# Attention in steps of one group of four heads, and an expert layer that opens with three units ahead of its gates

### What is the reference?

```python
x = x + _L0_xattn_ref(ctx_1024, _layernorm(x), conv_w, conv_b, 256, 256, 4)  # rows moved, one convolution
# L0_ffn, on _layernorm(x): 8 experts, top 2, softmax of the two logits
    a = xin @ W[e]
    b = xin @ V[e]
    y = a * (b * jax.nn.sigmoid(b)) @ W_out[e]
    out = out.at[tok].add(y * w)
# L1_xattn, q = _layernorm(x), k = v = context, 16 heads of 8
    attn = jax.nn.softmax(jnp.einsum('bhqd,bhkd->bhqk', qh, kh) * scale, axis=-1)
    out = jnp.einsum('bhqk,bhkd->bhqd', attn, vh)
    return out @ Wo.T + bo
# L1_ffn, on _layernorm(x): 160 experts, top 8 of sigmoid, and a shared expert
    h1 = jax.nn.silu(jnp.einsum('th,eih->eti', x, w_gate))
    routed = jnp.einsum('eti,ehi->th', h1 * combine.T[:, :, None], w_down)
```

### Which lines change?

Opening: units 0, 1 and 2 of the first expert layer make b and a ahead of the turned gates (before: unit 0 and b of unit 1, with a of unit 1 behind the turn); the keys' copies on ScalarE come earlier, GpSimd splits the keys and the late parameters later, and 14 products whose results are never read are put ahead of the first turn of rows. Ends: the last four units go by halves, so that the first half's accumulator is complete two units early, and its residual and norm run between the last products; more unread products stand in TensorE's waits. Attention: 8 steps of one group of four heads, each with its four tiles' scores, maxima, turn and heads; the scores of the next step and the second batch's queries stand among the heads of this one, and the second half's norm among the first steps. In the last layer, turns and gates come 2 to 3 products earlier, and two more pairs of units take three upward products where four stood.

```diff
-WEIGH0 = {2: (0,), 3: (1,), 4: (2,), 5: (3,), 6: (4,), 7: (5,), 8: (6, 7), 9: (8,), 10: (9,), 11: (10,), 12: (11,),
-          13: (12,), 14: (13,)}
+FIRST_WEIGHED = 3
+WEIGH0 = {3: (0,), 4: (1,), 5: (2,), 6: (3, 4), 7: (5,), 8: (6, 7), 9: (8,), 10: (9,), 11: (10,), 12: (11,), 13: (12,),
+          14: (13,)}
...
-LEAD1, CATCH_UP = 7, range(2, 10)
+LEAD1, CATCH_UP = 7, (*range(2, 10), 33, 34)
...
-ODD_AT, COMB_AT, GATES_AT, SHARED_AT = 5, 9, 11, 13
+ODD_AT, COMB_AT, GATES_AT, SHARED_AT, HIGH_AT = 6, 7, 8, 10, 10
...
-        nmax_pad = sb("nmax_pad", [P, 2, P])
         exps = gate1[0:C, :, :, :].rearrange("p a n e -> p (a n e)")[:, 0:NE * HALF].rearrange("p (i q) -> p i q", i=NE)
+        nmax_pad = gate1[:, :, :, :].rearrange("p a n e -> p (a n e)")[:, NE * HALF:NE * HALF + 2 * 4 * P]\
+            .rearrange("p (i t c) -> p i t c", i=2, t=NT // B)
...
+        def unit0(u):
+
+            if u < UNITS0 - 4:
+                return divmod(u, 2)
+            half, e = divmod(u - (UNITS0 - 4), 2)
+            return E0 - 2 + e, half
...
-            ln_std(2, 0, NT)
-            full_then_high(1, 1)
-
...
+            ln_std(2, 0, NT)
+            full_then_high(1, 1)
...
+            act.wait_ge(l0_down, UNITS0 - 2)
+            act.activation(yT[:, 0:HALF], acc[0], ACT.Copy).then_inc(yT_ready[0], 1)
+            act.preload_act_table(ACT.Sqrt)
+            ln_std_half(2, 0)
...
-            act.wait_ge(l0_down, UNITS0 - 1)
-            act.activation(yT[:, 0:HALF], acc[0], ACT.Copy).then_inc(yT_ready[0], 1)
-
-            act.preload_act_table(ACT.Sqrt)
-            ln_std_half(2, 0)
...
+            act.wait_ge(l0_down, UNITS0)
+            act.activation(yT[:, HALF:2 * HALF], acc[1], ACT.Copy).then_inc(yT_ready[1], 1)
...
-            def maxima(g):
-                act.wait_ge(nmaxT_psum, NT // B)
-                act.activation(q_stack[STACK:P, g, 0:T], bank[0][STACK:P, :], ACT.Copy).then_inc(q_max_ready[0], 1)
-
-            maxima(0)
-            maxima(1)
-            for i in range(B * H):
-                if i in (2, 4):
-                    maxima(1 + i // 2)
...
+            def head_exp(i):
                 act.wait_ge(scoresT_ready, i + 1)
                 wait(act, pv_done, i // HG - 1)
                 act.activation(exps[:, i % NE, :], bank[head_bank(i)][0:C, :], ACT.Exp, scale=SCALE).then_inc(exp_done, 1)
...
+            def maxima(g):
+                act.wait_ge(nmaxT_psum, g + 1)
+                act.activation(q_stack[STACK:P, g, 0:T], bank[0][STACK:P, :], ACT.Copy).then_inc(q_max_ready[0], 1)
+
+            def copy_group(n):
+                act.wait_ge(pv_done, n + 1)
+                wait(act, pv_turned, n - 1)
+                act.activation(pv_sb[:, n % 2, :], bank[values_bank(n)], ACT.Copy).then_inc(pv_copied, 1)
+
+            maxima(0)
+            ln_std_half(2, 1)
+            act.preload_act_table(ACT.Exp)
+            for i in range(0, 4):
...
+                head_exp(i)
+            query1(0)
+            head_exp(7)
+            copy_group(0)
+            maxima(2)
+            for i in range(8, 11):
+                head_exp(i)
+            query1(1)
+            head_exp(11)
+            copy_group(1)
+            maxima(3)
...
+            gate0(0)
             step(dve.tensor_tensor(comb0[:, :, :], first0[:, :, :], second0[:, :, :], ALU.add))
-            gate0(0)
...
+            gate0(1)
             dve.wait_ge(combT0_psum, 1)
             dve.tensor_copy(combT0[:, :], bank[6].bitcast(BF16)[0:3 * E0, :]).then_inc(combT0_ready, 1)
 
-            gate0(1)
-            for u in range(2, UNITS0 - 1):
+            gate0(2)
...
             add_half(0, 0, y_psum, 1)
-
             statistics_half(0)
-            add_half(1, 1, y_psum, 2)
+            for part in parts:
+                weigh0(u, part)
             normalise_half(2, 0)
-            statistics_half(1)
+            for part in parts:
+                low0(u, part)
             low_half(2, 0)
-            normalise_half(2, 1)
...
+            def take_max(k, t0, t1):
+
+                b, g = divmod(k, GROUPS)
+                for t in range(t0, t1):
+                    n = k * TILES + t
+                    dve.wait_ge(scores_ready, n + 1)
+                    dve.tensor_reduce(nmax[:, b * TILES + t, g * HG:(g + 1) * HG],
+                                      bank[6 + n % 2][:, 0:HG * C].rearrange("p (h c) -> p h c", h=HG),
+                                      AX.X, ALU.max, negate=True).then_inc(max_taken, 1)
+
+            def part_max(k):
+
+                b, g = divmod(k, GROUPS)
+                dve.wait_ge(max_taken, (k + 1) * TILES)
+                if k == 0:
+                    dve.wait_ge(pads_zeroed, 1)
+                wait(dve, nmaxT_psum, k - 1)
+                src = nmax[:, b * TILES:(b + 1) * TILES, g * HG:(g + 1) * HG]
+                dst, low = (nmax_pad[:, k % 2, :, STACK + i * H + g * HG:STACK + i * H + (g + 1) * HG] for i in range(2))
+                step(dve.tensor_copy(dst.bitcast(F32R), src))
+                dve.tensor_tensor(low.bitcast(F32R), src, dst, ALU.subtract).then_inc(nmax_ready, 1)
+
+            def copy_max(g):
+                dve.wait_ge(nmaxT_psum, GROUPS + g + 1)
+                dve.tensor_copy(q_stack[STACK:P, g, T:2 * T], bank[1][STACK:P, :]).then_inc(q_max_ready[1], 1)
...
-            for n in range(NT):
-                take_max(n)
-
-            for i in range(B * H):
-                if NAT <= i < NAT + NT:
-                    for k in range(2):
...
+            def whole_max(k):
+                take_max(k, 0, TILES)
+                part_max(k)
+
+            def max_and_copy(k):
+
+                take_max(k, 0, TILES // 2)
+                copy_max(k - 1 - GROUPS)
+                take_max(k, TILES // 2, TILES)
+                part_max(k)
+
+            query_low(0)
+            query_low(1)
+            add_half(1, 1, y_psum, 2)
+            statistics_half(1)
+            whole_max(0)
+            query_low(2)
+            query_low(3)
+            whole_max(1)
+            normalise_half(2, 1)
+            low_half(2, 1)
+            whole_max(2)
+            whole_max(3)
+            whole_max(4)
+            max_and_copy(5)
...
+            def filler(at, count):
+
+                for _ in range(count):
+                    mm(bank[at], hi("wq", 0, P), par_hi[:, 0:HALF], start=True, stop=True)
 
...
+            for _ in range(14):
+                mm(bank[7], par_hi[:, 0:P], par_hi[:, 0:HALF], start=True, stop=True)
             transpose_rows(NT + B)
...
             b0(1)
+            a0(1)
+            b0(2)
             turn_comb0()
-            a0(1)
-            for u in range(2, UNITS0):
+            a0(2)
+            for u in range(FIRST_WEIGHED, UNITS0):
                 for v in WEIGH0.get(u, (UNITS0 - 2, UNITS0 - 1)):
...
+            pe.wait_ge(l0_gated, UNITS0 + 1)
+            transpose_back(0, 0, NT // 2)
             down0(UNITS0 - 2)
+            pe.wait_ge(l0_silu, UNITS0)
+            filler(2, 4)
+            pe.wait_ge(var_ready, 3)
+            filler(2, 5)
+            transpose_rows(2 * NT + B, 0, NT // 2)
             down0(UNITS0 - 1)
-            transpose_back(0)
-
-
-            transpose_rows(2 * NT + B, 0, NT // 2)
             for g in range(GROUPS):
                 c = (g * STACK, (g + 1) * STACK)
                 pe.wait_ge(xT_lo_ready, 3)
                 three(bank[2 + g][0:STACK, :], (hi("wq", *c), lo("wq", *c)), cols(0), True, True).then_inc(q_psum, 1)
-            transpose_rows(2 * NT + B, NT // 2, NT)
+            transpose_back(0, NT // 2, NT)
...
+            def scores(k, t0, t1):
+
+                b, g = divmod(k, GROUPS)
+                if b == 0:
+                    pe.wait_ge(q_lo_ready, g + 1)
+                else:
+                    pe.wait_ge(q1_lo_ready, g + 1)
+                for t in range(t0, t1):
+                    n = k * TILES + t
+                    wait(pe, max_taken, n - 1)
+                    mm(bank[6 + n % 2][:, 0:HG * C], q_stack[0:STACK, g, (b * TILES + t) * P:(b * TILES + t + 1) * P],
+                       k_stack[0:STACK, b, g * HG:(g + 1) * HG, :].rearrange("p h c -> p (h c)"),
+                       start=True, stop=True).then_inc(scores_ready, 1)
+
+            def turn_max(k):
+
+                b, g = divmod(k, GROUPS)
+                pe.wait_ge(nmax_ready, k + 1)
+                wait(pe, q_max_ready[b], g)
+                if k == GROUPS:
+                    pe.wait_ge(q1_full_ready, GROUPS)
+                for t in range(TILES):
+                    last = nc.tensor.transpose(bank[b][:, t * P:(t + 1) * P], nmax_pad[:, k % 2, t, :], ident)
+                last.then_inc(nmaxT_psum, 1)
+
+            def heads(i0, i1):
+
+                for i in range(i0, i1):
+                    b, h = divmod(i, H)
+                    pe.wait_ge(q_max_ready[b], h // HG + 1)
+                    if i == 0:
+                        pe.wait_ge(q_lo_ready, GROUPS)
```

(240 more changed lines are left out.)

72 lines of the change are left out of this document (12 added, 60 removed).

### Where does the old version spend its time?

The page is one execution under the profiler, slowest core; times in us unless marked ns, Lnnn a source line. Parts: engine busy times, 40 slices in busy tenths (PEclk is TensorE's granted clock), DMA queues, the critical chain, the costliest instruction groups (busy, mean ns, idle before and its releaser), DMA issues.

```text
span 429.9 us, 5329 instructions
## 1 busy us (share of the span) xinstructions
PE 385.9 (90%) x1694; PEld 284.1 (66%) x1694; DVE 356.7 (83%) x500; ACT 276.1 (64%) x422; POOL 131.9 (31%) x112
## 2 busy tenths in 40 slices
PE   0587999999587988899999999999999999999995
PEld 0475777776354433756877677777887788878883
DVE  3987887877876566775999999998899889989996
ACT  1460644654358573577777768877888787867762
POOL 3435055742004099223133213321332243210000
PEclk9958999999978699699999999999999999999999
DMA  6301111202000013117985599759995789951721
GB/s 189 134 0 37 39 39 38 74 17 100 0 0 2 0 49 101 49 40 161 211 214 134 136 228 219 173 146 204 221 212 147 159 216 226 208 123 55 178 63 50
DMA packets 25691, 49.34 MB, mean 115 GB/s; under 512 B 2223, under 2 KB 6343, under 8 KB 25663
## 3 DMA queue, kind: packets, MB, share of 16 engines
q1 hardware_dynamic: 24375, 47.46, 45.7%
q10 hardware_dynamic: 1288, 1.53, 1.2%
HBM read 47.97 MB, written 1.02 MB: 114 GB/s over the span
## 4 chain that ended last, share of the span: by engine, by line
PE 65%; DVE 18%; issue 6%; DMA 5%; ACT 3%; SPq 1%; ACTq 1%; DVEq 0%
PE psum L1242 19%; PE psum L1243 17%; PE psum L1244 17%; DMA raw<-w_in 3%; PE psum L1432 2%; PE psum L1463 2%; DVE values_room L1198 2%; DVE stats L861 1%; DVE nmax L1058 1%; SPq L450 1%; DVE xn L873 1%; DVE stacks L1202 1%; DVE hw L1198 1%; PE psum L1404 1%; PE psum L1339 1%
## 5 line engine op out<-in xcount | busy, mean ns | idle before, releaser
L1242 PE MATMUL psum<-xT_hi,w_hi 128*128 128x512 f32 x224 | 94.5, 422 | 3.0 <-ACT k L677 1.3
L1243 PE MATMUL psum<-xT_lo,w_hi 128*128 128x512 f32 x224 | 89.6, 400 | 0.0
L1244 PE MATMUL psum<-xT_hi,w_lo 128*128 128x512 f32 x224 | 89.3, 399 | 0.0
L1202 DVE TENSOR_TENSOR stacks<-hw,stacks 128x1024 fp32r<-128x1024 f32 x40 | 53.1, 1327 | 6.9 <-ACT stacks L805 6.4
L1242 PEld LDWEIGHTS psum<-xT_hi,w_hi 128*128 128x128 f32 x224 | 42.7, 191 | 22.5 <-issue 5.4
L805 ACT ACTIVATE stacks<-hw 128x1024 fp32r<-128x1024 f32 x40 | 42.2, 1056 | 12.5 <-DVE hw L1198 12.5
L1244 PEld LDWEIGHTS psum<-xT_hi,w_lo 128*128 128x128 f32 x224 | 42.8, 191 | 10.2
L1243 PEld LDWEIGHTS psum<-xT_lo,w_hi 128*128 128x128 f32 x224 | 42.9, 191 | 8.1 <-issue 0.2
L507 POOL TENSOR_TENSOR w_hi<-raw,const 128x512 fp32r<-128x512 f32 (+1 forms) x21 | 23.4, 1113 | 64.6 <-PE psum L1244 38.9
L543 POOL TENSOR_TENSOR h_all<-raw,h_all 128x512 fp32r<-128x512 f32 x12 | 20.9, 1742 | 68.7 <-ACT h_all L823 68.7
L540 POOL TENSOR_TENSOR w_lo<-raw,w_hi 128x512 fp32r<-128x512 f32 x15 | 25.9, 1725 | 51.4 <-ACT w_hi L814 51.4
(11 more groups left out here) (263 smaller groups left out, 839.9 us busy)
## 6 DMA issues: line engine op xcount, KB each, us to landing
raw<-w_in SPq DMA_DIRECT2D x20, 512.0 KB, 4.1
turned<-gate_dram SPq DMA_DIRECT2D x20, 512.0 KB, 7.1
more_room<-gate_dram SPq DMA_DIRECT2D x20, 512.0 KB, 7.7
gate<-gate_dram SPq DMA_DIRECT2D x20, 512.0 KB, 8.6
raw<-w_in SPq DMA_DIRECT2D x8, 384.0 KB, 3.1
resid<-x SPq DMA_DIRECT2D x1, 512.0 KB, 4.3
gate_dram<-gate_rows SPq DMA_DIRECT2D x1, 480.0 KB, 3.7
par<-split_in ACTq DMA_DIRECT2D x1, 464.0 KB, 8.4
```

The costliest lines, as they stand in the source:

```text
L1202: dve.tensor_tensor(h1_lo[w % NH1], weighed[w % NHW], h1_hi[w % NH1].bitcast(F32), ALU.subtract)\
L1242: mm(dst, wh, rh, start=start, stop=False)
L1243: mm(dst, wh, rl, start=False, stop=False)
L1244: return mm(dst, wl, rh, start=False, stop=stop)
```

### How long did it take before?

| | us |
|---|---|
| time, median of 3 runs | 432.86 (430.48 to 433.47) |
| the profiled execution's own time | 431.72 |
| its span | 429.9 |
| TensorE (PE) busy | 385.9 (90%) |
| VectorE (DVE) busy | 356.7 (83%) |
| ScalarE (ACT) busy | 276.1 (64%) |
| GpSimd (POOL) busy | 131.9 (31%) |

### Faster or slower?

New time over old: 1.0397, so slower.

The kernel with the change takes 449.05 us (median of 4, 448.12 to 449.88); the kernel before, run beside it, takes 431.78 (430.48 to 433.47). The ratio is 1.0397 (95% interval 1.0347 to 1.0447).

A forecast was written before the change was run, and what follows sets the result against it. The bound was taken as a chain through VectorE and ScalarE leaving TensorE idle or at the lower clock. Opening 4 + ends 11 - heads 6 + last layer 1 = 10 us less: 422.5 us, range 414 to 430.

The forecast's parts named there:

- Opening, 4 us less: First expert layer's opening: three units ahead and earlier key copies remove two TensorE waits and lower-clock products; 4 of 4.9 us.
- the layer behind is filled by TensorE: First expert layer after its opening: TensorE fills it, so most of the opening's 4.9 us reaches the end.
- Ends, 11 us less: Last upward products to first head: halves, full-clock queries and only one group's maxima cut 30.9 us to 20, 11 less.
- Heads, 6 us given back: Attention heads: moved maxima and second-half norm, plus handoffs between engines, raise 32.16 us to 38, 6 back.
- Last layer, 1 us less: Last layer: its opening gives perhaps 1 us, and the shift carries through it.
- The strongest way to the other side: Heads: eight steps don't overlap, 6.5 us each instead of 4.75; 52 us, ending near 437; slower by over 1%: 0.07.

### Why was the prediction wrong?

I had forecast 422.5 us, 10 less; the kernel became 17 us slower. **The main cause is the order of GpSimd's list in the first expert layer.** GpSimd splits each expert's weights into high and low parts, those of the upward products (b and a) and those of the downward ones apart. The change moved the weighing, and with it the downward products, back by one unit in TensorE's order. GpSimd's downward split of an expert waits for the downward products of the expert two before it, whose place it takes, and the upward split and the keys' split that TensorE and ScalarE need next stand behind it. With those splits put ahead of that wait, and everything else of the change kept, the kernel took 433.17 us, a ratio of 1.0012 (0.9961 to 1.0064) to the kernel before, and the expert layer 76.69 us instead of 90.23. With only the upward splits ahead the kernel took 438.71 us, and with only the keys' and parameters' splits put back to their old place 446.18.

- *Opening, 4 us less, because two waits and products at the lower clock go.* Right as far as the fourth unit, which started 3.33 us earlier. The step that failed was the next one, that "the layer behind is filled by TensorE", so that the gain carries through. It had been filled with no slack: before the change the split for unit 6 ended at 58.88 us and unit 6 began at 58.93. After it TensorE stopped for 5.11 and 5.08 us and then ran 5.49 and 3.89 us at half the clock, so the layer took 90.23 us instead of 78.43. I had counted what a later weighing lets TensorE do, and not which engine waits for what it delays. Even with GpSimd's list in order the term was too large: the layer then took 76.69 us, 1.74 less than before, and with the old opening (one unit ahead) under the new ends it took 76.97. In that last run TensorE's wait for the gates was 1.64 us instead of 2.15 and the products behind it ran at full clock (0.39 us instead of 0.63), so the price of the lower clock that I had counted isn't paid every time.
- *Ends, 11 us less.* Right in kind, a little too large: 20.46 us instead of 29.64 from the last upward product to the first head, 9.2 less.
- *Heads, 6 us given back.* The term was mis-sized: 42.36 us instead of 31.29, 11.1 more. With the same steps and other things changed, the heads took from 41.58 us at full clock to 48.47 at 0.79 of it. I had looked at VectorE (estimated 30 us, measured 25.30); the moved work weighs more on TensorE, 33.93 us at full clock against 28.66 at 0.84 before, and on ScalarE, 29.00 us against 21.02. The two parts of the stretch look different (windows after the change, the second 1.4 us longer than the stretch; columns PE, PEld, DVE, ACT, POOL, clock):

```profile
138.22:160.31 22.09, 16.70 (x86) 8.96 (x87) 9.62 (x29) 19.27 (x33) 3.81 (x3) 1.00 0.00 0
160.31:182.00 21.69, 18.65 (x118) 10.10 (x118) 16.61 (x39) 10.39 (x18) 9.27 (x9) 1.00 0.09 25
```

  In the first, ScalarE is busy 19.27 of 22.09 us: the second batch's queries and the maxima's copies stand in one line with the exps. In the second, TensorE is busy 18.65 of 21.69, and putting the next maxima earlier there brought nothing (435.15 us against 433.17 without it), though that run also moved GpSimd's last splits among the steps. These limits are read from the trace; no run here isolates them.
- *Not in the sum: the last norm, 4.2 us more.* GpSimd's first splits for the last layer wait for the last maxima, which in steps come at the end of the attention and not in its middle, so they fall on the norm. With that wait left out the kernel took 446.31 us: the stretch of the norm shrank from 15.29 to 12.40 us and the heads grew from 42.36 to 44.86.
- *Last layer, 1 us less.* Right: 1.45 us less.
- *The strongest way to the other side* named steps of 6.5 us that don't overlap. They took 42.36 / 8 = 5.3 us on average, and that was not what decided: with the old opening and the steps kept the kernel took 436.86 us, ratio 1.0095 (1.0051 to 1.0140).

Without the stops the five terms are about -1.7, -9.2, +11.1, +4.2 and -1.5, which is +2.9; the run with the ordered list lay 0.5 us above the kernel before (interval -1.7 to +2.8). The ends' gain and the heads' loss cancel, and even a well-ordered list gives no 10 us.

### What carries over to other kernels?

Moving work later on one engine moves every semaphore that this work raises: list who waits for them, and what stands behind that wait in the waiter's own queue. An engine that is busy for 38% of a stretch (34.32 of 90.23 us) can still set its end, if its list is in the wrong order; the price is paid where the consumer had no slack. And when a stage is spread over another, add up the moved work for each engine, not only for the one that looked loaded.

### What did the runs show that was not expected?

VectorE's norm of a 128x128 tile from and to its own memory took 0.28 us (1.11 for four) while GpSimd was idle and 0.95 us (3.80 for four) while GpSimd was splitting weights. Timeline of VectorE after the change, and of GpSimd at the same time:

```profile
186.48 3.80 DVE L898 TENSOR_SCALAR xn<-resid,mv,rstd 128x128 f32<-128x128 f32 x4
...
192.78 2.10 DVE L898 TENSOR_SCALAR xn<-resid,mv,rstd 128x128 f32<-128x128 f32 x4
```

```profile
186.69 1.04 POOL L504 TENSOR_TENSOR h_all<-raw,const 128x512 fp32r<-128x512 f32 x1
187.80 1.28 POOL L507 TENSOR_TENSOR h_all<-raw,h_all 128x512 fp32r<-128x512 f32 x1
```

Before the change, with GpSimd idle:

```profile
175.34 1.11 DVE L873 TENSOR_SCALAR xn<-resid,mv,rstd 128x128 f32<-128x128 f32 x4
```

VectorE advances here by about one operation for each of GpSimd's. The maxima read from the accumulators did not suffer: two of them took 0.86 us while GpSimd split weights (with the splits released earlier) and 0.87 without. The Trainium skill, SBUF — State Buffer, "Who interferes with whom", says that VectorE in its two-port mode and GpSimd contend for a shared pair of ports: whoever issues first has it for the whole instruction, and the other "fully blocks". The trace agrees, with 0.95 us instead of 0.28; that the norm runs in that mode is not shown. The same section says that an operation with two inputs in that memory contends with GpSimd's reads as well; a subtraction of 16 columns took 1.27 us in the heads with GpSimd at work and 0.17 without, which agrees too.

The same collision stood in the opening of the kernel before, where TensorE waited 2.15 us for the gates' parts. Beside GpSimd's splits of the keys and the late parameters (33.11 to 36.85 us) two of VectorE's operations on the gates took 1.40 and 0.79 us:

```profile
33.29 1.40 DVE L997 TENSOR_TENSOR comb<-first,second 128x64 f32<-128x64 f32 x1
...
36.11 0.79 DVE L1005 CAST parts<-comb 128x64 bf16<-128x64 f32 x1
```

After the change, with these splits later, they took 0.22 and 0.20 us. That is 1.77 of the 2.15 us, so moving the splits alone might have removed most of this wait without a third unit ahead; no run tried that.
